# Residual and output bias added in one VectorE pass, from PSUM

**Profile.** The page is one execution under the profiler, slowest core; times in us unless marked ns, Lnnn a source line. Parts: engine busy times, 40 slices in busy tenths (PEclk is TensorE's granted clock), DMA queues, the critical chain, the costliest instruction groups (busy, mean ns, idle before and its releaser), DMA issues.

```text
span 88.5 us, 1581 instructions
## 1 busy us (share of the span) xinstructions
PE 73.3 (83%) x364; PEld 55.9 (63%) x364; DVE 53.9 (61%) x262; ACT 44.7 (50%) x136; POOL 48.7 (55%) x103
## 2 busy tenths in 40 slices
PE   3996999898999999999999999969985658655400
PEld 3765877586869878896888888637833544632300
DVE  0100333969397698679778967966693695190380
ACT  0005103346816764982878297378819937248000
POOL 6424264322100674997496199439627944967940
PEclk9999999999999999999999999999999999999985
DMA  0797999975977999960003002000300120030123
GB/s 0 245 255 214 365 402 384 318 258 137 285 239 262 389 398 399 385 228 18 0 0 119 7 0 101 18 4 0 119 0 0 50 73 3 0 119 0 40 79 119
DMA packets 7386, 13.34 MB, mean 151 GB/s; under 512 B 1090, under 2 KB 1346, under 8 KB 7378
## 3 DMA queue, kind: packets, MB, share of 16 engines
q1 hardware_dynamic: 6208, 11.38, 36.4%
q10 hardware_dynamic: 1170, 1.86, 6.5%
HBM read 11.13 MB, written 2.11 MB: 150 GB/s over the span
## 4 chain that ended last, share of the span: by engine, by line
PE 55%; DVE 18%; ACT 7%; DMA 5%; issue 4%; POOL 4%; SPq 2%; POOLq 1%; DVEq 0%
PE ps_v L308 15%; PE ps_l L297 12%; PE ps_y L372 7%; DMA w_sb<-w_dram 5%; DVE x_fm L469 5%; PE ps_sd L355 5%; PE ps_p L345 5%; PE ps_y L364 4%; DVE stats L480 4%; ACT n_tm L605 3%; PE ps_y L297 2%; SPq L238 2%; PE ps_sd L317 2%; POOL x3c L706 2%; PE ps_t L334 1%
## 5 line engine op out<-in xcount | busy, mean ns | idle before, releaser
L308 PE MATMUL ps_v<-wt_sb,x_fm 128*128 128x320 f32 x64 | 20.0, 437 | 0.3 <-ACT v_tm L565 0.3
L715 POOL TENSOR_TENSOR scaled<-n_tm,gc_sb 128x256 f32<-128x256 f32 x14 | 9.9, 726 | 10.8 <-ACT n_tm L605 10.8
L706 POOL TENSOR_TENSOR x3c<-x_tm,gc_sb 128x256 f32<-128x256 f32 x16 | 11.3, 725 | 6.4 <-DMA gc_sb<-table_dram 6.4
L297 PE MATMUL ps_l<-x_fm,w_sb 128*128 128x256 f32 x56 | 13.3, 380 | 0.7 <-DMA w_sb<-w_dram 0.7
L308 PEld LDWEIGHTS ps_v<-wt_sb,x_fm 128*128 128x128 f32 x64 | 11.1, 190 | 3.6 <-issue 0.9
L297 PEld LDWEIGHTS ps_l<-x_fm,w_sb 128*128 128x128 f32 x56 | 10.6, 190 | 3.0 <-issue 1.4
L413 DVE SCALAR_TENSOR_TENSOR x_fm<-ps_l,w_sb,x_fm 128x256 f32<-128x256 f32 x14 | 6.1, 479 | 9.2 <-PE ps_l L297 9.2
L480 DVE BATCH_NORM_STATS2 stats<-ps_y 128x6 f32<-128x256 f32 x16 | 6.1, 424 | 8.7 <-PE ps_y L372 8.7
L561 ACT ACTIVATE ps_v<-pre 128x128 f32<-128x128 f32 x8 | 2.2, 281 | 17.5 <-DVE pre L418 17.5
L355 PE MATMUL ps_sd<-x_fm,wt_sb 128*128 128x257 f32 x32 | 9.1, 407 | 2.0 <-DVE x_fm L469 2.0
L372 PE MATMUL ps_y<-wt_sb,z_fm 128*128 128x256 f32 x32 | 8.4, 385 | 2.3 <-ACT x_tm L600 2.3
(11 more groups left out here) (64 smaller groups left out, 118.1 us busy)
## 6 DMA issues: line engine op xcount, KB each, us to landing
wt_sb<-w_dram SPq DMA_DIRECT2D x8, 257.5 KB, 6.8
w_sb<-w_dram SPq DMA_DIRECT2D x8, 257.0 KB, 5.1
gc_sb<-table_dram SPq DMA_DIRECT2D x8, 256.0 KB, 8.7
out_dram<-out_tm SPq DMA_DIRECT2D x7, 256.0 KB, 2.0
wt_sb<-w_dram SPq DMA_DIRECT2D x5, 321.0 KB, 4.6
x_fm<-xT_dram SPq DMA_DIRECT2D x5, 256.0 KB, 4.8
wt_sb<-w_dram ACTq DMA_DIRECT2D x3, 321.0 KB, 4.9
x_fm<-xT_dram ACTq DMA_DIRECT2D x3, 256.0 KB, 2.9
```

Source lines behind the costliest of these rows:

```text
L297: mm = nc.tensor.matmul(l0_bank[b][:, m * SEQ:(m + 1) * SEQ], w0_sb[b][:, k * DIM + m * P:k * DIM + (m + 1) * P], x0_fm[b][:, k, :], start ...
L308: mm = nc.tensor.matmul(ps_v[:, s * 512:s * 512 + V_COLS], x1_fm[b][:, k, s * P:(s + 1) * P], wt_sb[b][:, k * V_COLS:(k + 1) * V_COLS], st ...
L706: nc.gpsimd.tensor_tensor(x3c[b][:, s, :], x3_tm[b][:, s, :], gc_sb[b][:, DIM:2 * DIM], ALU.add).then_inc(x3c_ready, 1)
L715: nc.gpsimd.tensor_tensor(scaled[b][:, s, :], n_tm[b][:, s, :], gc_sb[b][:, 0:DIM], ALU.mult).then_inc(scaled_ready, 1)
```

**Starting point.**

| what | before |
|---|---|
| median of three runs | 90.1 us (89.54 to 90.27) |
| the profiled execution, its time | 90.17 us |
| its span | 88.5 us |
| TensorE matmul busy | 73.3 us, 83% of the span |
| VectorE busy | 53.9 us, 61% |
| ScalarE busy | 44.7 us, 50% |
| GpSimd busy | 48.7 us, 55% |
| chain that ended last | TensorE 55%, VectorE 18%, ScalarE 7%, DMA 5%, GpSimd 4% |
| x3 copies on ScalarE | 8, 590 ns each |
| residual additions on GpSimd | 16, 725 ns each |

**Task.**

```python
x = x + (x @ W0[i0] + b0[i0])                      # layer 0
x = x + pooled_attention(x, W1, b1, v, mask[i1])   # layer 1
x = x + (x @ W2[i2].T + b2[i2])                    # layer 2, gives x3
z = relu(x @ Wd[i3] + bd[i3])                      # layer 3, on x3
y = x + z @ Wu[i3] + bu[i3]
out = x + (layer_norm(y) * g[i3] + b[i3])
```

**Modification.** VectorE adds the row to the transposed x3 right from PSUM, in one instruction of 512 columns, and writes the residual. ScalarE's copy, its buffer and GpSimd's additions are gone, and the up projection waits for VectorE's pass. In stages up to the seventh, the pass stands ahead of the block and row maxima (the minimum of the negated scores and the two masked rows); from the eighth on it stands behind them. The bias table is loaded and computed earlier (between `x1(0)` and `x1(1)`), and its rows are read back earlier among the loads.

```diff
@@ SyncE, loads @@
             load_w2(3, i2[0])
+            sp.wait_ge(table_ready, 1)
+            sp.dma_start(table_dram[:, :], table[:, 0:2 * DIM]).then_inc(table_out, 16)
             load_x(4)
             load_w0(4, i0[4])
             load_w3(1, i3[1])
...
             load_w2(4, i2[1])
+            i3 += rows_of(ids_sb, 3, 2, BATCHES, w3.shape[0], SP_ENGINE)
+            sp.wait_ge(table_out, 16)
+            load_gc(0, i3[0])
             load_x(5)
...
@@ TensorE @@
             def adapter_up(b):
                 pe.wait_ge(z_ready, all_of(b))
-                pe.wait_ge(x3tm_ready, all_of(b))
+                pe.wait_ge(x3c_ready, all_of(b))
@@ VectorE @@
+            def output_residual(b):
+                dve.wait_ge(gc_in[b], 16)
+                dve.wait_ge(x3t_done, all_of(b))
+                nc.vector.tensor_tensor(x3c[b][:, :, :], ps_y[:, :].rearrange("p (s d) -> p s d", s=TB),
+                                        gc_sb[b][:, DIM:2 * DIM].rearrange("p (o d) -> p o d", o=1).to_broadcast([P, TB, DIM]),
+                                        ALU.add).then_inc(x3c_ready, 1)
...
             x1(0)
+            bias_rows()
             x1(1)
...
                     if b + 2 < BATCHES:
                         x1(b + 2)
+                if C and b < LAST:
+                    output_residual(b - 2)
+                if A:
                     block_maxima(b)
                     row_maxima(b, 0)
                     row_maxima(b, 1)
-                if b == 0:
-                    bias_rows()
+                if C and b >= LAST:
+                    output_residual(b - 2)
@@ ScalarE @@
-            def copy_x3(b):
-                act.wait_ge(x3t_done, all_of(b))
-                nc.scalar.copy(x3_tm[b][:, :, :].rearrange("p s d -> p (s d)"), ps_y[:, :]).then_inc(x3tm_ready, 1)
...
             load_w2(0, first)
+            act.dma_start(table[:, :], rows).then_inc(rows_in, 16)
             act.dma_start(b1_sb[:, :], b1.to_broadcast([P, ATT])).then_inc(b1_in, 16)
...
-                if C:
-                    copy_x3(b - 2)
@@ GpSimd @@
-            def output_residual(b):
-                pool.wait_ge(gc_in[b], 16)
-                pool.wait_ge(x3tm_ready, all_of(b))
-                for s in range(TB):
-                    nc.gpsimd.tensor_tensor(x3c[b][:, s, :], x3_tm[b][:, s, :], gc_sb[b][:, DIM:2 * DIM], ALU.add).then_inc(x3c_ready, 1)
```

More of the change, by code:

```diff
@@ L104, in build @@
         z_fm = each("z_fm", [P, SEQ], 2)
-        x3_tm = each("x3_tm", [P, TB, DIM], 2)
         x3c = each("x3c", [P, TB, DIM], 2)
@@ L196, in build @@
         z_ready = sem("z_ready")
-        x3tm_ready = sem("x3tm_ready")
         ntm_ready = sem("ntm_ready")
@@ L256, in _ @@
             load_w2(4, i2[1])
+            i3 += rows_of(ids_sb, 3, 2, BATCHES, w3.shape[0], SP_ENGINE)
+            sp.wait_ge(table_out, 16)
+            load_gc(0, i3[0])
             load_x(5)
             load_w0(5, i0[5])
-            i3 += rows_of(ids_sb, 3, 2, BATCHES, w3.shape[0], SP_ENGINE)
             load_w3(2, i3[2])
-            sp.wait_ge(table_ready, 1)
-            sp.dma_start(table_dram[:, :], table[:, 0:2 * DIM]).then_inc(table_out, 16)
+            load_w2(5, i2[2])
+            load_gc(1, i3[1])
             load_x(6)
             load_w0(6, i0[6])
-            load_w2(5, i2[2])
             load_w3(3, i3[3])
-            sp.wait_ge(table_out, 16)
-            load_gc(0, i3[0])
+            load_w2(6, i2[3])
+            load_gc(2, i3[2])
             load_x(7)
             load_w0(7, i0[7])
[L271 to L276, removed]
+            load_w3(4, i3[4])
+            load_w2(7, i2[4])
             for b in range(3, BATCHES):
                 load_gc(b, i3[b])
+                if b + 2 < BATCHES:
+                    load_w3(b + 2, i3[b + 2])
             for b in range(LAST):
@@ L551, in _ @@
             dve.wait_ge(rstd_ready, all_of(LAST))
-            dve.wait_ge(x3c_ready, all_of(LAST, TB))
+            dve.wait_ge(x3c_ready, all_of(LAST))
             for s in range(TB):
@@ L624, in _ @@
             load_x(2)
-            act.dma_start(table[:, :], rows).then_inc(rows_in, 16)
             load_w2(2, i2[1])
@@ L715, in output @@
                     nc.gpsimd.tensor_tensor(scaled[b][:, s, :], n_tm[b][:, s, :], gc_sb[b][:, 0:DIM], ALU.mult).then_inc(scaled_ready, 1)
-                pool.wait_ge(x3c_ready, all_of(b, TB))
+                pool.wait_ge(x3c_ready, all_of(b))
                 if b >= 3:
@@ L736, in _ @@
             x3_biases(2)
-            output_residual(0)
             add_identity(5)
@@ L743, in _ @@
             x3_biases(4)
-            output_residual(1)
             for b in range(4, BATCHES + 2):
@@ L751, in _ @@
                 output(b - 3)
-                output_residual(b - 2)
             y_rstd(LAST)
```

**Estimate beforehand.** TensorE was taken to bound the kernel while the first six batches enter, then, after 54.7 us, a chain through VectorE, GpSimd and ScalarE. Terms: 0.2 + 1.2 + 0.2 = +1.6 us, less a little slack: 91.5 us, range 90.5 to 92.3.

**After the run.** Slower: a run takes 4.7% more time than it did.

The changed kernel takes 94.25 us in the median of six executions (93.39 to 94.77), the kernel before, run beside it, 90.84 us (89.54 to 92.39). The ratio is 1.047 with a 95% interval of 1.038 to 1.056: slower, and by more than the range held. The ratio leaves out executions that lie more than 1.5% above the fastest of the same kernel, which here takes out some of before and none of the changed kernel; over all executions the medians differ by 3.4 us.

What follows compares the result with a forecast made beforehand.

Steps and rivals of the forecast that it cites:

- Direction and place: Whole kernel: slower, at a chance of 0.67, with most of the added time from batch 5's late pass in the eighth stage.
- The late place, +1.2 us: Eighth stage: the pass behind the minimum and both masked rows ends near 70.45, so the up projection starts 1.2 us later.
- The pass at 0.7 us: VectorE's new 512-column pass, estimated at 0.7 us from comparable instructions of 349 ns (128 columns) and 479 ns (256).
- The stages before the eighth, +0.2 us: Full stages: the pass fills VectorE's idle time, hardly moving TensorE; seventh stage: ScalarE's later exponentials may cost some 0.2 us.
- VectorE's idle gaps: In a full stage, VectorE's idle 0.28 us before the score minimum and 0.41 us before the statistics.
- The last two stages, +0.2 us together: Last two stages: a 0.7 us VectorE pass replaces a 0.58 us copy on the chain, +0.2 us together.
- The way to the other side: Stages seven to ten: freed ScalarE and GpSimd shorten VectorE-ScalarE round trips by more than the late pass costs; 89.0 us.
- GpSimd's last additions, nothing gained: Last batch: removing GpSimd's 1.4 us of additions gains nothing, since VectorE's variance releases the reciprocal root 0.19 us of idle later.
- statistics, x3 and the following transposes wait for it in turn: After the eighth stage's late pass: the up projection starts 1.2 us later, and these later steps wait for the pass too.

**Why the prediction missed the size.**

The main cause of the outcome: the up projection of batch 5, in the stage where batch 7 enters, waits for a VectorE pass that stands behind the minimum and two masked rows. TensorE's idle time after the transposes grew from 0.77 to 1.88 us, and in both profiled executions of the changed kernel its granted clock then fell to half, which costs more than the wait: +1.53 us against +1.12. With batch 5 alone put back to ScalarE's copy and GpSimd's additions the kernel took 91.53 us, against 93.89 for the changed one and 90.6 for before on the same chip; with the wait left in place and TensorE kept at work through it by four products that nobody reads, 92.06 us.

- **Direction and place: right.** It said slower, in the main through this one late pass. The late pass alone, put into the kernel before, gave 92.47 us against 90.60.
- **The late place, +1.2 us: right.** From the transposes to the projection it is 2.48 us instead of 1.36, +1.12.
- **The pass at 0.7 us: right.** It took 689 to 692 ns in the eight batches. The Trainium skill, in "VectorE: DVE Perf Modes", section on the TRN2 errata, has a formula for a float32 addition of two tensors, (N + 151)/0.96 ns, which gives an estimate of 691 ns at 512 columns; the trace agrees, with one operand in PSUM here.
- **The stages before the eighth, +0.2 us: the sum right by luck, its parts wrong.** The prediction held that in the full stages the pass would fit into VectorE's idle gaps and hardly move TensorE, and that the seventh would cost some 0.2 us. The gaps took the pass in, but x3 comes 0.14 us later within a stage, and a full stage lasts 8.07 instead of 7.94 us. Three of them cost 0.42 us, which the sum put at nothing; the seventh cost 0.14, near its 0.2. The eighth stage's transposes stood only 0.22 us late because this execution happened to be 0.33 us ahead at 28 us; two executions of one program (the changed kernel with the wait filled) had these transposes at 68.33 and 69.30 us.
- **The last two stages, +0.2 us together: short.** +0.18 and +0.17 us.
- **The way to the other side did not show.** The freed ScalarE and GpSimd were to shorten the round trips of the late stages; no stretch there became shorter by more than 0.02 us.
- **GpSimd's last additions, nothing gained: right.** The reciprocal root still starts 0.08 us after the variance (87.70 after 87.62), with GpSimd now idle for 1.73 us before it, and the last stretch is 6.47 us against 6.49.
- **The step that failed: that after the late pass "statistics, x3 and the following transposes wait for it in turn".** The prediction moved the late chain by 1.2 us as a block, at its old durations, and gave no term to TensorE's clock. These durations hold at a full clock only. In the profile the up projection took 2.02 us instead of 1.10 and the attention products behind it 1.78 instead of 1.14, and x3 of batch 6 began 3.91 us after the projection instead of 2.38: +1.53 us, the largest term of all, and absent from the sum.

The sum as measured is 0.22 + 1.12 + 1.53 + 0.18 + 0.17 - 0.02 = 3.2 us, the difference of the two profiled spans; without the clock's term it is 1.7 us, beside the 1.6 forecast. That these two agree so well is luck, as the head start of 0.33 us stands against the 0.42 us of the full stages. The median lies further off than this profile. Four other executions of that series had a lower mean clock still (0.929 to 0.947 at 94.1 to 94.8 us, against 0.960 at 93.39). The one traced execution with so low a mean (0.943, 95.99 us) had a second fall, at the start of the program; whether these four had it too is not shown.

The wait isn't the whole story of the clock. With batch 5's pass ahead of the maxima the wait was 1.54 us, only 0.18 above before, and the profiled execution still fell to 0.50 afterwards; and 9 of 24 executions of the kernel before have a low mean clock. Where in the program those fell is not known, as none of them was traced. Little work on TensorE is not enough for a fall either: in the profile of before it worked 0.82 us of the 2.00 from 80.00 and 1.10 of the next 2.00, all at a granted clock of 1.00. What the counts show is that the added wait goes with many low executions (11 of 12 of the changed kernel, 9 of 24 of before), and that there are few when the wait is filled with products (1 of 10) or when batch 5 goes back to the copy (2 of 10). Why the fall comes in one execution and not in the next, no run here shows, and it stays open. The Trainium skill, in "TensorE: Matmul & The Clock Gate", Part 1, says that one kernel can meet the gate at another phase from run to run; that would fit and was not tested.

**What to carry to other kernels.**

Where TensorE has little to do, price an added wait twice: once as the wait, and once, as a risk, as the products behind it at half clock. Compare the granted clock over many executions, since one profile shows only one draw, and look in the profile where it fell, since a mean doesn't tell. When an operation moves to another engine, look at what stands ahead of it there in program order, not at that engine's busy share: 0.7 us on VectorE cost more than 0.6 us on ScalarE because of the 1.4 us in front of it. And where a wait can't be removed, products that nobody reads can pay: four of them were worth 1.8 us here.

**What the runs showed of the hardware.**

- A stretch of 2.5 us with 0.63 us of TensorE work was followed by 3.3 us at a granted clock of 0.51; the same stretch with 2.35 us of work was followed by 1.00. With the clock down, the four instructions of the up projection took 2.00 to 2.04 us instead of 1.10.
- The fall does not always come right behind the wait: with only the late pass added to the kernel before, the projection ran at full clock and the clock fell about 1.6 us later (0.91 over the first 2.0 us, 0.50 after that), in the products after it, at much less cost to the chain: x3 of the next batch still began 2.37 us after the projection, and the next projection came 6.86 us after this one, against 6.60 without a fall.
- The clock can fall at the start of the program too. In one execution of the changed kernel TensorE waited 2.21 us for the first weights; the clock was at 0.50 from 9 to 11 us, and the first eight products of layer 0 took 3.54 us instead of 1.97.
- What a low clock goes with in time: of 24 executions of the kernel before, the 15 with a mean granted clock of 0.977 or more took 90.5 us in the median, the 9 with 0.963 or less 92.2 us.
